# Gathers written out without an index copy, slot weights spread over steps, and two PSUM buffers emptied at other places of a step

**Trace summary.** The page is one execution under the profiler, slowest core; times in us unless marked ns, Lnnn a source line. Parts: engine busy times, 40 slices in busy tenths (PEclk is TensorE's granted clock), DMA queues, the critical chain, the costliest instruction groups (busy, mean ns, idle before and its releaser), DMA issues. The chain is left out here.

```text
span 1473.4 us, 29609 instructions
## 1 busy us (share of the span) xinstructions
PE 1272.8 (86%) x8562; PEld 1133.7 (77%) x8563; DVE 955.4 (65%) x2480; ACT 691.1 (47%) x2065; POOL 523.8 (36%) x642
## 2 busy tenths in 40 slices
PE   2499999999994696988888886999999999999995
PEld 1499989989993474876676765888888888888884
DVE  4244545445434887655554555888888888888888
ACT  2266566556652272333333333555545554455444
POOL 5011111111112335556555553433334333333332
PEclk8799999999986898999999998999999999999998
DMA  5444413441206502444444444111111111111012
GB/s 178 72 73 80 73 32 56 79 75 36 48 8 236 214 1 69 142 133 134 133 132 126 131 126 147 50 47 45 43 43 44 48 43 43 43 49 44 28 28 71
DMA packets 80946, 117.99 MB, mean 80 GB/s; under 512 B 10736, under 2 KB 64624, under 8 KB 80880
## 3 DMA queue, kind: packets, MB, share of 16 engines
q1 hardware_dynamic: 64992, 77.39, 19.6%
q0 software_dynamic: 13824, 37.77, 9.2%
q10 hardware_dynamic: 2064, 2.10, 0.4%
HBM read 81.56 MB, written 35.65 MB: 80 GB/s over the span
## 5 line engine op out<-in xcount | busy, mean ns | idle before, releaser
L1369 POOL DMA_INDIRECT yg<-y_scratch,gidx x128 | 122.6, 958 | 341.9 <-DVE mix L1540 319.3
L1473 ACT ACTIVATE e<-psS,negmax 128x256 f32<-128x256 f32 x256 | 118.3, 474 | 240.8 <-DVE negmax L1549 240.8
L1143 POOL DMA_INDIRECT xg<-xn_scratch,idx x160 | 158.0, 988 | 129.0 <-PE psXr L1157 79.0
L1166 PE MATMUL psGr<-xT,wgu 128*128 128x128 f32 x1280 | 172.5, 278 | 6.6 <-ACT xT L1186 5.3
L1166 PEld LDWEIGHTS psGr<-xT,wgu 128*128 128x128 f32 x1280 | 157.2, 193 | 8.7 <-ACT xT L1186 6.4
L535 POOL TENSOR_TENSOR hlo<-hid,hhi 128x256 fp32r<-128x256 f32 x64 | 47.2, 737 | 308.5 <-ACT hhi L367 308.5
L350 ACT ACTIVATE e<-e,negmax 128x128 f32<-128x128 f32 x128 | 51.4, 401 | 163.9 <-DVE negmax L446 163.6
L1220 DVE TENSOR_TENSOR hid_r<-psGr,sil_r 128x128 f32<-128x128 f32 x160 | 46.6, 291 | 118.9 <-ACT sil_r L1191 105.1
L1186 ACT ACTIVATE xT<-psXr 128x256 f32<-128x256 f32 x160 | 61.5, 384 | 130.8 <-PE psXr L1157 130.6
L1549 DVE TENSOR_REDUCE negmax<-psS 128x2 f32<-128x512 f32 x128 | 88.5, 692 | 49.1 <-PE psS L640 47.5
L1157 PEld LDWEIGHTS psXr<-ident,xg 128*128 128x128 f32 x320 | 35.4, 142 | 95.6 <-DMA xg<-xn_scratch,idx 80.3
(11 more groups left out here) (271 smaller groups left out, 4261.2 us busy)
## 6 DMA issues: line engine op xcount, KB each, us to landing
y_scratch<-y SPq DMA_DIRECT2D x160, 128.0 KB
expert_w<-in_experts SPq DMA_DIRECT2D x4, 3072.0 KB, 24.6
raw_head<-in_heads SPq DMA_DIRECT2D x16, 512.0 KB, 3.2
qst<-qk_scratch SPq DMA_DIRECT2D x48, 128.0 KB, 4.9
kst<-qk_scratch SPq DMA_DIRECT2D x48, 128.0 KB, 4.9
qk_scratch<-qch SPq DMA_DIRECT2D x8, 512.0 KB, 2.9
qk_scratch<-kch SPq DMA_DIRECT2D x8, 512.0 KB, 3.9
xg<-xn_scratch,idx POOLq DMA_INDIRECT x160, 2.8
```

The lines of the kernel that those rows point to most:

```text
L1143: pool.indirect_dma_start(xg[:, s.q], None, routed["xn_dram"], bass.IndirectOffsetOnAxis(ap=idx[:, s.q], axis=0)).then_inc(gathered[s.q], 16)
L1166: m = pe.matmul(psG[b.k % 2][:, P * j:P * (j + 1)], wgu[:, b.k % 2, 256 * c + P * j:256 * c + P * (j + 1)], xT[:, b.k % 2, c * P:(c + 1) * ...
L1369: pool.indirect_dma_start(yg[:, q], None, routed["y_dram"], bass.IndirectOffsetOnAxis(ap=gidx[:, s.par, 2 * s.g + j:2 * s.g + j + 1], axis ...
L1473: m = act.activation(e[:, c], psS[b][:, 256 * i:256 * i + 256], ACT.Exp, bias=negmax[:, c:c + 1], accum_out=den[:, c:c + 1])
```

**Starting point.**

| what | before |
|---|---|
| median of 3 runs | 1464.68 us |
| profiled execution, its own time | 1475.23 us |
| its span in the trace | 1473.4 us |
| busy in the span: TensorE, VectorE, ScalarE, GpSimd | 86%, 65%, 47%, 36% |
| first and last transpose of gathered tokens (psX) start at | 562.8 us, 883.5 us |
| granted TensorE clock in 560 to 580 us, and from 600 to 800 us | 0.73, 1.00 |
| granted TensorE clock in 40 to 280 us (layer 0), and in 1100 to 1400 us (attention 1) | 0.94, 0.95 |
| TensorE busy in 1100 to 1400 us | 287.38 of 300 us |
| gathered tile, from issue to landing, lowest, median and highest | 2.7, 2.8, 4.4 us |
| the three slot weight operations, 8 times each, mean | 0.680, 0.692, 0.686 us |
| in the expert stage on VectorE, each tile: wgu, hid, y | 0.435, 0.291, 0.41 us |

**Task.**

```python
def reference(x, ...):
    xn = layernorm(x)
    s = causal_attention(xn, Wq, Wk, Wv, Wo)           # softmax(q k / 4), upper triangle masked
    g = silu(fwht(silu(xn @ W1.T) * (xn @ W3.T)) @ W2.T)
    x = x + s * g
    xn = layernorm(x)
    s = attention(xn, w_qkv, w_o)      # values = sum over q of probs, times v, for each k
    # experts: 8 of 32 for each token, chosen by group and by score
    gate = ragged_dot(xs, w_gate, group_sizes)         # xs: the tokens, sorted by expert
    up = ragged_dot(xs, w_up, group_sizes)
    down = ragged_dot(silu(gate) * up, w_down, group_sizes)
    routed = (down[unsort].reshape(T, K, H) * tkw[..., None]).sum(axis=1)
    g = silu(routed + shared)
    return x + s * g
```

**Modification.** In layer 0 ScalarE's half of emptying psF (gate_out) goes ahead of the exponentials of step 2, and the high half of psC (ctx_hi) from step 5 to step 4. On VectorE both counterparts come right behind the masked row maximum of their step, ahead of the other work of the step. In the expert stage GpSimd's loop over the 160 gathers is written out, and each gather reads its token numbers from ids itself: the copy to idx and the wait for it are gone. The loops of the other engines have their first three turns of 8 tiles written out, not one, and the slot weights are computed one operation in each of 24 tiles, not three in each of 8. In attention 1 GpSimd's loop is written out too, and its gathers read their row numbers from slots, with no copy to gidx.

```diff
--- before.py
+++ after.py
@@ -383,6 +383,8 @@
             act.activation(cxhi[:].rearrange("p g s -> p (g s)"), psC[:], ACT.Copy).then_inc(cxhi_ok, 1)
 
         def step(h, b, a, before):
+            if before is not None and h == 2:
+                gate_out(before)
             if b is not None:
                 exp(b, h)
                 if a is not None and h == 3:
@@ -393,12 +395,10 @@
                     gate_tanh(b, h // 2)
                 else:
                     hid_hi(b, h // 2)
-            if before is not None and h == 2:
-                gate_out(before)
             late = lagging(h, 2, b, before)
             if late:
                 eT_copy(*late)
-            if before is not None and h == 5:
+            if before is not None and h == 4:
                 ctx_hi(before)
             if a is not None and h == 11:
                 values(a)
@@ -498,6 +498,11 @@
         def step(h, b, a, before):
             if b is not None:
                 row_max(b, h)
+            if before is not None and h == 2:
+                gate_out(before)
+            if before is not None and h == 5:
+                ctx_lo(before)
+            if b is not None:
                 if a is not None:
                     if h == 0:
                         x_stats(a)
@@ -511,12 +516,8 @@
                     gate(b, h // 2)
             if before is not None and h == 0:
                 reciprocals(before)
-            if before is not None and h == 2:
-                gate_out(before)
             if before is not None and h == 3:
                 normalise(before)
-            if before is not None and h == 5:
-                ctx_lo(before)
             if before is not None and h == 9:
                 gated(before)
             if b is not None and before is not None and h == 11:
@@ -1095,7 +1096,6 @@
         return ctx.enter_context(nc.semaphore("r_" + name))
 
     w, ids, owner = routed["w"], routed["ids"], routed["owner"]
-    idx = sb("idx", [P, RING, 1], I32)
     xg = sb("xg", [P, RING, 256])
     xT = sb("xT", [P, 2, 256])
     sil = sb("sil_r", [P, 2, P])
@@ -1108,17 +1108,18 @@
     stored = [sem(f"stored{i}") for i in range(4)]
     match = sb("match", [P, 2, 8, 32])
     matched = sem("matched")
-    idx_ok, xT_ok, xTc_ok, wgu_ok, gu_ok, sil_ok, hid_ok, d_ok, y_ok = (
-        sem(n) for n in ("idx_ok", "xT_ok", "xTc_ok", "wgu_ok", "gu_ok", "sil_ok", "hid_ok", "d_ok", "y_ok"))
+    xT_ok, xTc_ok, wgu_ok, gu_ok, sil_ok, hid_ok, d_ok, y_ok = (
+        sem(n) for n in ("xT_ok", "xTc_ok", "wgu_ok", "gu_ok", "sil_ok", "hid_ok", "d_ok", "y_ok"))
     wait_done = t["wait_done"]
     block = ctx.enter_context(nc.Block())
     exists = lambda n: not isinstance(n, int) or n >= 0
 
     def drive(eng, step, lag):
 
-        for k in range(RING):
-            step(Tile(0, k), True)
-        with eng.Fori(1, NBLK // RING) as i:
+        for i in range(3):
+            for k in range(RING):
+                step(Tile(i, k), True)
+        with eng.Fori(3, NBLK // RING) as i:
             for k in range(RING):
                 step(Tile(i, k), True)
         for k in range(lag):
@@ -1133,16 +1134,10 @@
 
     @block.gpsimd
     def _(pool):
-        def step(s, new):
-            wait(pool, xT_ok, s.n - RING + 1)
-            pool.sem_inc(wait_done, 1)
-            src = ids[:, s.n:s.n + 1] if isinstance(s.n, int) else ids[:, bass.ds(s.n, 1)]
-            pool.tensor_copy(idx[:, s.q], src).then_inc(idx_ok, 1)
-            pool.wait_ge(idx_ok, s.n + 1)
-            pool.sem_inc(wait_done, 1)
-            pool.indirect_dma_start(xg[:, s.q], None, routed["xn_dram"], bass.IndirectOffsetOnAxis(ap=idx[:, s.q], axis=0)).then_inc(gathered[s.q], 16)
-
-        drive(pool, step, 0)
+        for n in range(NBLK):
+            q = n % RING
+            wait(pool, xT_ok, n - RING + 1)
+            pool.indirect_dma_start(xg[:, q], None, routed["xn_dram"], bass.IndirectOffsetOnAxis(ap=ids[:, n:n + 1], axis=0)).then_inc(gathered[q], 16)
 
     @block.tensor
     def _(pe):
@@ -1196,17 +1191,19 @@
     def _(dve):
         regs = [dve.alloc_register(f"expert{j}") for j in range(2)]
 
-        def slot_weights(k):
-
+        def slot_weights(n):
+
+            k, part = n // 3, n % 3
             r = slice(2 * k, 2 * k + 2)
             by_slot = lambda z: routed[z][:, r].unsqueeze(2).to_broadcast([P, 2, 8, 32])
             keys = routed["best_key"][:, r].unsqueeze(3).to_broadcast([P, 2, 8, 32])
-            wait(dve, matched, 3 * k)
-            dve.tensor_tensor(match[:], by_slot("key"), keys, ALU.is_equal).then_inc(matched, 1)
-            dve.wait_ge(matched, 3 * k + 1)
-            dve.tensor_tensor(match[:], match[:], by_slot("chosen"), ALU.mult).then_inc(matched, 1)
-            dve.wait_ge(matched, 3 * k + 2)
-            dve.tensor_reduce(routed["weights"][:, r], match[:], AX.X, ALU.add).then_inc(matched, 1)
+            wait(dve, matched, n)
+            if part == 0:
+                dve.tensor_tensor(match[:], by_slot("key"), keys, ALU.is_equal).then_inc(matched, 1)
+            elif part == 1:
+                dve.tensor_tensor(match[:], match[:], by_slot("chosen"), ALU.mult).then_inc(matched, 1)
+            else:
+                dve.tensor_reduce(routed["weights"][:, r], match[:], AX.X, ALU.add).then_inc(matched, 1)
 
         def step(s, new):
             if new:
@@ -1218,8 +1215,8 @@
                 dve.wait_ge(sil_ok, b.n + 1)
                 wait(dve, d_ok, b.n - 1)
                 dve.tensor_tensor(hid[:, b.k % 2], psG[b.k % 2][:, P:2 * P], sil[:, b.k % 2], ALU.mult).then_inc(hid_ok, 1)
-            if isinstance(s.i, int) and s.i == 0:
-                slot_weights(s.k)
+            if new and isinstance(s.i, int):
+                slot_weights(s.n)
             if exists(s.n - 2):
                 b = s.back(2)
                 dve.wait_ge(d_ok, b.n + 1)
@@ -1292,11 +1289,10 @@
     psQK, psV, psS, psC, psO = [ps("psQ1"), ps("psK1")], ps("psV1"), [ps("psS10"), ps("psS11")], ps("psC1"), [ps("psO0"), ps("psO1")]
 
     zeros = sb("zeros", [P, 1024])
-    gidx = sb("gidx", [P, 2, 8], I32)
     gw = sb("gw", [P, 2, 8])
     yg = sb("yg", [P, 4, 256])
     mix = sb("mix", [P, 2, 256])
-    gidx_ok, gw_ok, mixed, f_ok = (sem("a1_" + n) for n in ("gidx_ok", "gw_ok", "mixed", "f_ok"))
+    gw_ok, mixed, f_ok = (sem("a1_" + n) for n in ("gw_ok", "mixed", "f_ok"))
     wait_done = t["wait_done"]
     gathered = [sem(f"a1_gathered{i}") for i in range(4)]
     raw_in = [sem("head_in0"), sem("head_in1")]
@@ -1350,29 +1346,20 @@
             pool.wait_ge(whi_ok, 2 * i + par + 1)
             pool.tensor_tensor(wlo[:, par], raw[:, par], whi[:, par].bitcast(F32), ALU.subtract).then_inc(wlo_ok, 1)
 
-        def of_tile(buf, s):
-            return buf[:, s.head] if isinstance(s.head, int) else buf[:, bass.ds(s.head, 1)].rearrange("p o k -> p (o k)")
-
         def gather(s):
 
             if s.g == 0:
                 wait(pool, mixed, 8 * s.head - 8)
-                pool.sem_inc(wait_done, 1)
-                pool.tensor_copy(gidx[:, s.par], of_tile(routed["slots"], s)).then_inc(gidx_ok, 1)
-                pool.tensor_copy(gw[:, s.par], of_tile(routed["weights"], s)).then_inc(gw_ok, 1)
-                pool.wait_ge(gidx_ok, s.head + 1)
-                pool.sem_inc(wait_done, 1)
+                pool.tensor_copy(gw[:, s.par], routed["weights"][:, s.head]).then_inc(gw_ok, 1)
             for j in range(2):
                 q = (2 * s.k + j) % 4
                 wait(pool, mixed, 2 * s.n + j - 3)
-                pool.sem_inc(wait_done, 1)
                 pool.indirect_dma_start(yg[:, q], None, routed["y_dram"],
-                                        bass.IndirectOffsetOnAxis(ap=gidx[:, s.par, 2 * s.g + j:2 * s.g + j + 1], axis=0)).then_inc(gathered[q], 16)
+                                        bass.IndirectOffsetOnAxis(ap=routed["slots"][:, s.head, 2 * s.g + j:2 * s.g + j + 1], axis=0)).then_inc(gathered[q], 16)
 
         def add_tile(s):
             pool.wait_ge(mixed, 8 * s.head + 8)
-            dst = of_tile(f, s)
-            pool.tensor_tensor(dst, mix[:, s.par], dst, ALU.add).then_inc(f_ok, 1)
+            pool.tensor_tensor(f[:, s.head], mix[:, s.par], f[:, s.head], ALU.add).then_inc(f_ok, 1)
 
         def step(s, last=False):
             gather(s)
@@ -1385,9 +1372,7 @@
         pool.memset(one[:], 1.0).then_inc(zeroed, 1)
         pool.memset(zeros[:], 0.0).then_inc(zeroed, 1)
         pool.wait_ge(zeroed, 2)
-        for k in range(8):
-            step(Step(0, k))
-        with pool.Fori(1, NH // 2 - 1) as i:
+        for i in range(NH // 2 - 1):
             for k in range(8):
                 step(Step(i, k))
         for k in range(8):
```

**Effect.** New time over old: 0.9298, so faster.

The kernel after takes 1363.37 us (median of 4 runs, 1361.98 to 1366.31), beside 1468.39 us of the kernel before. The ratio is 0.9298, 95% interval 0.9256 to 0.934: faster by 7%. The forecast was 1404 us, so the direction was right and the size, 61 us forecast and 105 us measured, was not.

What follows compares the result with a forecast made beforehand. GpSimd's gathers, with their copy, were taken to set the expert stage's pace, and TensorE without it. 1465 - 60 (experts) + 7 (clock) - 8 (layer 0) = 1404 us, between 1388 and 1424.

Steps and rivals of the forecast that it cites:

- The later 136 tiles: Expert stage: the tiles after the first 24 go at 1.54 instead of 1.96 us, 57 us less.
- What bounded GpSimd, "the copy": Expert gathers: 1.96 us apart with the copy, 1.25 us without; then TensorE sets the pace at 1.54 us.
- The first 24 tiles: Expert stage: about 2.0 us each afterwards for VectorE's own work and slot weights, 48 us, some 3 us less.
- The clock in the expert stage: Expert stage: a busier TensorE may be granted less clock, giving back up to 11 us, counted as 7.
- Layer 0: Layer 0: emptying psC and psF earlier removes perhaps half of TensorE's waits of 9.9 and 6.8 us, 8 us.
- Attention 1: Attention 1: TensorE is busy for 287 of 300 us and GpSimd idles between gathers, so nothing changes.
- The strongest way to the other side, the clock at 0.73: Expert stage: at granted clock 0.73 a tile takes 2.1 us, total about 1480 us; slower by over 1% had chance 0.01.

**Why the prediction was wrong.**

The forecast was 1404 us and the kernel took 1363.4 us, beside 1468.4 us before. The main cause of the measured outcome is the one that was forecast: in the expert stage GpSimd's cycle for a gather fell from 1.96 us to below the 1.54 us that TensorE needs for a tile. The stage went from 320.7 to 252.1 us, 68.6 of the 112.4 us between the two profiled spans. With half of the edit to the gathers alone (the copy gone, or the increments gone) it went to 259.8 or 261.4 us. The total missed its range (1388 to 1424 us) on the fast side because of two terms outside this stage, layer 0 (23 us) and attention 1 (12 us), and two inside it, the first tiles and the clock (7 us each).

- **The later 136 tiles, forecast 57 us less.** Right. From the 24th tile's hid to the last it took 271.1 us before and 213.8 us after, 57.3 us less.
- **What bounded GpSimd, "the copy".** Right as a sum, incomplete as a reason: the idle 0.79 us between copy and gather were not all the copy's. With the copy kept and only the semaphore increments gone (and the loop written out), they were 0.27 us, copy and gather repeated after about 1.48 us, and the kernel took 1419.2 us in one run. With the copy gone and an increment kept it took 1405.5 us in one run; the 14 us between the two are layer 0, unchanged in both, which ended 16 us apart in these two executions. An increment behind a wait that held went with 0.52 us, with a copy or without. Only with the copy did it lengthen GpSimd's cycle; without one it passed beside the gather ahead. Either half of the edit was enough.
- **The first 24 tiles, forecast 3 us less.** Mis-sized: it was 10.4 us (47.3 to 36.9 us), about 8.5 of them from the slot weights, since with only the gathers edited these tiles took 45.3 or 45.4 us. The 3 us do not follow from the forecast's own figures either: 321 us less 136 tiles at 1.96 us leave 54 us for the first 24, 6 us more than the 48 us it put afterwards. The forecast added VectorE's durations (1.14 + 0.69 us and gaps, about 2.0 us a tile). In the trace their recorded durations overlap: four operations with 1.81 us of durations repeat every 1.55 us.
- **The clock in the expert stage, counted as 7 us lost.** It did not come: with TensorE busy for 60.00 of 60 us the granted clock was 1.00, and so it was from 540 to 780 us. A busier TensorE was the wrong thing to fear. In layer 0 of the kernel before each of the seven falls of the clock came at or within 2.4 us after the end of a wait of TensorE.
- **Layer 0, forecast 8 us less.** This step failed by a factor of four: it was 30.8 us. The forecast took TensorE's waits for psC and psF at their own length, 16.7 us, of which half would go, and put the clock at nothing here. Half was about right for the waits: the wait for psC (9.9 us) went, the one for psF (6.8 us) moved to ctxn (7.2 us), and TensorE's idle time fell by 10.6 us. What was left out is the clock. The layer spent 37.5 us at 1.2 GHz, in seven short stretches, six of which began within 2.4 us after the end of a wait for psC and one as a wait for psF ended, and the kernel after spent none; TensorE's busy time for practically the same instructions fell by 20.4 us. Over four traces of the unchanged layer each microsecond at the lower clock goes with 0.47 us of time, which makes the clock some 18 us. With the moves of layer 0 alone the ratio was 0.980, with psC alone emptied earlier 0.982, with psF alone 0.9965.
- **Attention 1, "nothing changes there".** This step failed too: the stage lost 12.1 us, and with its edit alone the kernel's ratio was 0.989. GpSimd idles there, but not all of its work is off the path. Once a head it splits weights for 4.8 us, VectorE's probs lasts until the second split is over, and TensorE waits for probs. GpSimd answered a finished mix after 0.28 us instead of 0.81 us, so TensorE's wait went from 1.45 to 1.12 us a head, 5.2 us in all; waits elsewhere grew a little, and TensorE's idle time in the stage fell by 3.7 us (41.6 to 37.9 us). The other 8.4 us are its busy time for the same 3200 products (535.8 to 527.4 us), with 19 us less at half clock. That the shorter waits kept the clock up is likely and not shown.
- **The strongest way to the other side, the clock at 0.73.** It did not come. The stretch at 0.73 before lay at the start of the expert stage, where TensorE was busy for 12.22 of 20 us; after, the granted clock in the same 560 to 580 us was 1.00 with TensorE busy for 19.99 us.

**What to carry to other kernels.**

Where one engine's queue sets the pace, take its cycle apart into work, wait and what stands between them: a semaphore increment between a wait that holds and the gather behind it went with 0.52 us here, more than the 0.19 us of the copy it followed. Price a wait of TensorE with the granted clock beside it, by stretches short enough to show one level; here 10 us of waits for psC came with 37 us at half clock, which cost about 18 us more. An engine that idles for half of a stage may still hold the path for a few microseconds once a head; look for an operation whose duration is several times its usual one, here 3.39 us for two operations that take 0.88 us elsewhere.

**What was not expected of the hardware.**

- A gather on GpSimd starts 0.27 to 0.30 us after what it waits for, or after the gather ahead of it; with an increment of a semaphore between a holding wait and the gather it is 0.79 to 0.81 us after what the wait is for, with a copy ahead of it or without one.
- TensorE ran for 60 us in the middle of the expert stage (640 to 700 us) with no idle time at a granted clock of 1.00, with 168 GB/s of DMA beside it.
- The unchanged layer 0 had between 20.5 and 54.6 us at half clock from one execution to the next, which moved its end by 16 us. A part of what looks like noise between runs of the kernel before (1463 to 1486 us) may be this; the kernel after spread over 1362 to 1366 us.
- Waits of TensorE of equal length (1.46 us for psC, 1.58 us for ctxn) differ in whether the clock falls behind them, and so do two waits for psC of 1.46 us each in one execution. Why stays open.
